# VectorE adds the attention mask, products move in front of the output products, and TensorE multiplies constants in two idle stretches

### What does this kernel compute?

```python
scores = jnp.einsum('bhsk,bhtk->bhst', qq, kk) / scale
scores = jnp.where(causal_mask, scores, -jnp.inf)
att_dot = jax.nn.softmax(scores, axis=-1) @ vv
att_mem = sigma_q @ mem / (sigma_q @ z)
att = beta * att_mem + (1.0 - beta) * att_dot
out = att.reshape(Bsz, SEG, H * DV) @ Wo
```

### What does the change do?

VectorE adds the mask: once, after the normalisation, TensorE multiplies mask and permutation into bank 3 and VectorE copies the result to SBUF as fp32 (`mask_f`); in each head step VectorE adds it to the scores from PSUM, and maximum and subtraction then read SBUF. The mask product in `soft_scores` is gone. `transpose_x` goes batch by batch and waits for each batch alone; both column blocks are complete only with the last batch. Step 16 of the first half issues the q and k projection of step 18 (of the second half's second head) at its end, in front of the output products, and step 17 no longer does; of the cross attention's last four products two move behind the near products, in front of the output products, and ScalarE's two copies move with them, between two splits. TensorE multiplies constants: four 128 x 512 fp32 products of the memset tile `sigma` at the very start, two more after the first transposes, and four of the identity with x once the owners are known. Nobody reads these results.

```diff
@@ scalar
-            def cross_copy(part):
-
-                for i in range(4):
-                    n = part * 4 + i
+            def cross_copy(some):
+
+                for n in some:
+                    i = n % 4
...
-                    cross_copy(0)
+                    cross_copy(range(4))
                     near_weights(s.n)
-                    cross_copy(1)
+                    cross_copy(range(4, 6))
...
             split_att(HB)
+            cross_copy(range(6, 8))
             split_att(HB + 1)
@@ vector
             normalise(1)
+            dve.wait_ge(mask_mixed, 1)
+            dve.tensor_copy(mask_f[:, :], c.bank[3][:, 0:HB * SEG])
...
                 dve.wait_ge(soft_done, s.n + 1)
-                dve.tensor_reduce(row_max[:, :, :], soft_ps, AX.X, ALU.max).then_inc(max_ready, 1)
+                dve.tensor_tensor(shifted[:, :, :, :].rearrange("p j g t -> p (j g t)"), c.bank[2][:, 0:HB * SEG], mask_f[:, :],
+                                  ALU.add).then_inc(masked_ready, 1)
+                dve.wait_ge(masked_ready, s.n + 1)
+                dve.tensor_reduce(row_max[:, :, :], shifted[:, :, :, :], AX.X, ALU.max).then_inc(max_ready, 1)
                 dve.wait_ge(max_ready, s.n + 1)
-                dve.tensor_tensor(shifted[:, :, :, :], soft_ps, row_max[:, :, :].unsqueeze(3).to_broadcast([P, HP, 2, SEG]),
+                dve.tensor_tensor(shifted[:, :, :, :], shifted[:, :, :, :], row_max[:, :, :].unsqueeze(3).to_broadcast([P, HP, 2, SEG]),
                                   ALU.subtract).then_inc(shifted_ready, 1)
@@ tensor
             def transpose_x(half):
-                for k in range(KD):
-                    pe.wait_ge(xn_ready, (half + 1) * HB)
-                    for b in range(HB):
+                for b in range(HB):
+                    pe.wait_ge(xn_ready, half * HB + b + 1)
+                    for k in range(KD):
                         last = pe.transpose(c.bank[4 + k][:, b * S:(b + 1) * S],
                                             c.xn[:, half * HB + b, k * P:(k + 1) * P], c.ident[:, :])
-                    last.then_inc(xt_done, 1)
+                        if b == HB - 1:
+                            last.then_inc(xt_done, 1)
+
+            def keep_busy(times):
+
+                filled = sigma[:, :, :, :].rearrange("p a b t -> p (a b t)")
+                for _ in range(times):
+                    pe.matmul(c.bank[2][:, :], filled[:, 0:P], filled[:, 0:BANK], start=True, stop=True)
...
-                pe.matmul(c.bank[2][:, 0:HB * SEG], mixed_b[:, :], mask[:, :, :], start=True, stop=False,
-                          skip_group_check=True)
                 for b in range(HB):
...
-                                         start=False, stop=True, skip_group_check=True)
+                                         start=True, stop=True, skip_group_check=True)
...
+            pe.wait_ge(fills_ready, 1)
+            keep_busy(4)
             pe.wait_ge(consts_ready, 6)
-            pe.wait_ge(fills_ready, 1)
+            pe.matmul(c.bank[3][:, 0:HB * SEG], mixed_b[:, :], mask[:, :, :], start=True, stop=True).then_inc(mask_mixed, 1)
             transpose_x(0)
+            keep_busy(2)
...
             def step(s):
-                if not s.at(HALVES - 1, H - 1):
+                if s.at(HALVES - 1, H - 1):
+                    cross_products(range(4))
+                elif not s.at(HALVES - 1, 0):
                     next_half = s.half + 1 if s.at(s.half, H - 1) else s.half
                     project(s.n + 1, next_half, 1 - s.member, True)
-                else:
-                    cross_products(0)
...
                 else:
-                    cross_products(1)
+                    cross_products(range(4, 6))
...
                     linear_scores(s.n + 1)
+                if s.at(0, H - 1):
+                    project(s.n + 2, 1, s.member, True)
+                elif s.at(HALVES - 1, H - 1):
+                    cross_products(range(6, 8))
                 if s.at(s.half, H - 1):
                     output(s.half)
@@ tensor, expert phase
             pe.wait_ge(owner_known, 1)
+            for _ in range(4):
+                pe.matmul(c.bank[7][:, :], c.ident[:, :], c.x_sb[:, 0:2, :], start=True, stop=True)
             pe.wait_ge(picks_known, 1)
```

More of the change, by code:

```diff
@@ L167, in attention_phase @@
     mixed_b = sb("a_mixed_b", [P, P], BF16)
+    mask_f = sb("a_mask_f", [P, HB * SEG], F32)
     q_sb = qk[:, 0:TOK].rearrange("p (b t) -> p b t", b=HB)
@@ L200, in attention_phase @@
     soft_done, lin_done = sem("soft_done"), sem("lin_done")
+    mask_mixed, masked_ready = sem("mask_mixed"), sem("masked_ready")
     max_ready, shifted_ready, probs_ready = sem("max_ready"), sem("shifted_ready"), sem("probs_ready")
@@ L361, in near_weights @@
                 act.activation(weights_t[0:SEG, :, :, :], t_ps[0:SEG, :, :, :], ACT.Copy).then_inc(wt_near_ready, 1)
-            def cross_copy(part):
-                for i in range(4):
-                    n = part * 4 + i
-                    out = (c.v[:, 2 * i:2 * i + 2, :].rearrange("p b n -> p (b n)") if part
+            def cross_copy(some):
+                for n in some:
+                    i = n % 4
+                    out = (c.v[:, 2 * i:2 * i + 2, :].rearrange("p b n -> p (b n)") if n >= 4
                            else c.k_t[:, i // 2, (i % 2) * BANK:(i % 2 + 1) * BANK])
@@ L717, in output, with cross_products @@
                     last.then_inc(out_done, 1)
-            def cross_products(part):
+            def cross_products(some):
                 pe.wait_ge(kv_loaded, 32)
                 pe.wait_ge(v_ready, HALVES * H)
-                for i in range(4):
-                    n = part * 4 + i
+                for n in some:
+                    i = n % 4
                     if n >= 3:
                         pe.wait_ge(kv_copied, n - 2)
-                    if part == 0:
+                    if n < 4:
                         last = pe.matmul(c.bank[KV_BANKS[n % 3]][:, :], wkv[:, (i // 2) * P:(i // 2 + 1) * P],
```

### Where does the old version spend its time?

The page is one execution under the profiler, slowest core; times in us unless marked ns, Lnnn a source line. Parts: engine busy times, 40 slices in busy tenths (PEclk is TensorE's granted clock), DMA queues, the critical chain, the costliest instruction groups (busy, mean ns, idle before and its releaser), DMA issues. The chain is left out here.

```text
span 568.7 us, 11454 instructions
## 1 busy us (share of the span) xinstructions
PE 505.1 (89%) x4063; PEld 402.3 (71%) x4072; DVE 306.2 (54%) x703; ACT 301.3 (53%) x739; POOL 101.3 (18%) x125
## 2 busy tenths in 40 slices
PE   2989999998999999999898999998159999999970
PEld 1778888887998888888598777776125666666650
DVE  5376666665726666665384566665623323333334
ACT  4577777788317777776751588885103222212120
POOL 4110000013000000000001336450022332433320
PEclk9999999999899999999999999999559999999995
DMA  9411111122100111110000963210210111111117
GB/s 261 156 58 56 55 55 55 55 56 56 38 1 21 56 55 55 55 55 1 0 3 12 414 250 108 74 39 2 74 28 29 55 46 46 46 46 51 41 38 222
DMA packets 20689, 40.18 MB, mean 71 GB/s; under 512 B 2592, under 2 KB 10800, under 8 KB 19632
## 3 DMA queue, kind: packets, MB, share of 16 engines
q1 hardware_dynamic: 17808, 33.31, 17.5%
q0 software_dynamic: 2240, 6.04, 3.5%
q10 hardware_dynamic: 608, 0.39, 0.3%
HBM read 34.62 MB, written 5.11 MB: 70 GB/s over the span
## 5 line engine op out<-in xcount | busy, mean ns | idle before, releaser
L1561 PE MATMUL psum<-expert_w,e_x_cols 128*128 x184 | 88.1, 602 | 1.1 <-ACT e_x_cols L1393 1.1
L1406 ACT ACTIVATE e_inner_hi<-psum 128x512 fp32r<-128x512 f32 x23 | 13.7, 597 | 91.4 <-PE psum L1569 91.4
L651 PE MATMUL psum<-a_xt_hi,a_qk_hi 128*128 128x512 f32 x128 | 54.8, 428 | 2.3 <-DVE a_xt_lo L508 2.3
L651 PE MATMUL psum<-a_xt_lo,a_qk_hi 128*128 128x512 f32 x128 | 51.1, 399 | 0.0
L651 PE MATMUL psum<-a_xt_hi,a_qk_lo 128*128 128x512 f32 x128 | 50.9, 397 | 0.0
L1561 PEld LDWEIGHTS psum<-expert_w,e_x_cols 128*128 128x128 f32 x184 | 32.2, 194 | 25.1 <-issue 25.1
L963 ACT ACTIVATE x_probs<-psum,x_neg_max 128x128 f32<-128x128 f32 x128 | 45.3, 374 | 8.1 <-DVE x_neg_max L1021 8.1
L570 DVE COPY a_weights_t<-psum 64x256 f32<-64x256 f32 x32 | 13.7, 428 | 63.2 <-PE psum L766 63.2
L1508 DVE TENSOR_TENSOR e_inner_lo<-psum,e_inner_hi 128x512 fp32r<-128x512 f32 x23 | 15.9, 692 | 51.4 <-ACT e_inner_hi L1406 51.4
L780 PE MATMUL psum<-a_weights_t,a_v 64*128 64x64 f32 x256 | 34.9, 275 | 3.4 <-issue 2.5
L651 PE MATMUL psum<-a_wv_hi,a_xt_hi 128*128 128x256 f32 x128 | 36.1, 282 | 1.2 <-ACT a_v L388 1.2
(11 more groups left out here) (225 smaller groups left out, 1317.0 us busy)
## 6 DMA issues: line engine op xcount, KB each, us to landing
a_qk_raw<-in_wqk SPq DMA_DIRECT2D x32, 256.0 KB, 2.7
expert_w<-in_expert_w SPq DMA_DIRECT2D x8, 1024.0 KB, 12.4
a_wv_raw<-in_wv SPq DMA_DIRECT2D x17, 256.0 KB, 2.8
x_xn_t<-in_expert_wo SPq DMA_DIRECT2D x8, 512.0 KB, 3.5
x_sb<-in_x SPq DMA_DIRECT2D x2, 512.0 KB, 4.8
x_k_t<-in_wo SPq DMA_DIRECT2D x1, 1024.0 KB, 11.0
x_v<-in_wo SPq DMA_DIRECT2D x1, 1024.0 KB, 13.1
xn_dram<-xn SPq DMA_DIRECT2D x1, 1024.0 KB, 4.4
```

The lines of the kernel that those rows point to most:

```text
L651: last = pe.matmul(out, pick_l(left[a], k), pick_r(right[b], k), start=start and n == 0, stop=n == 3 * KD - 1, skip_group_check=not start)
L1406: act.activation(inner_hi[:, slot, :, :], t_ps, ACT.Copy).then_inc(t_ready, 1)
L1561: last = pe.matmul(h_ps[slot][i], x_cols[:, slot, k, :], c.expert_w[:, bass.ds(at + (i * KD + k) * M, M)], start=k == 0, stop=k == KD - 1)
```

### What were the times without the change?

| what | value |
|---|---|
| timed runs | 571.45, 570.67, 571.14 us; median 571.14 |
| the profiled execution | 570.46 us, its span 568.7 us |
| mean granted TensorE clock | 0.960 of full speed |
| busy: TensorE / weight loads / VectorE / ScalarE / GpSimd | 89% / 71% / 54% / 53% / 18% |
| attention, cross attention, experts | 0 to 311, 311 to 400, 400 to 569 us |

### What happened to the run time?

Faster: a run takes 1.0% less time than it did.

| | before | after |
|---|---|---|
| median of 16 runs each | 571.41 us | 567.07 us |
| lowest and highest | 570.45 and 574.68 us | 564.03 and 574.08 us |
| ratio, 95% interval | | 0.9899 [0.9872, 0.9926] |
| the profiled execution | 570.46 us, span 568.7 | 568.0 us, span 566.3 |
| mean granted TensorE clock in it | 0.960 | 0.958 |

The kernel is faster by about 1%, 5.8 us by the ratio. The single times of the change scatter more than those of before: eight lie between 564.0 and 566.1 us, one (the profiled one) at 568.0, seven between 572.2 and 574.1. With all 16 runs on each side the medians differ by 4.3 us.

The account below looks back on a forecast made before the run. The loop was taken as bound by transposes, ScalarE's copy and near products, not TensorE's queue. Terms 0.9 - 0.75 - 2.7 - 1.7 - 1.3 = -5.55 gave 564.9 from the profiled 570.46; with 0.68 for the median, 565.6 us, range 562.6 to 568.4.

Parts of the forecast that it names:

- The mask in the loop: Head loop: removing TensorE's mask products gains 0, since they lie in the shadow of ScalarE's copy.
- The rival by which the mask pays: Head loop: TensorE sets the step, so 5.8 us more go, giving 559.8; chance 0.08.
- VectorE's addition: Head steps: the added mask operation delays ScalarE where it has no idle cover; +0.9 us, bounds 0 and 3.4.
- The start: First projection: constants warm the array, but the clock may fall again before it; -0.75 us, bounds -1.55 and 0.
- End of the first half: Before the first output products: the moved projection fills TensorE's 1.88 idle and holds the clock; -2.7 us.
- The exposed wait for x: After the first half: following values wait for VectorE's last addition, about 0.7 us no longer hidden by the projection.
- End of the second half: Before the second output products: two moved cross products fill 1.7 of 2.27 idle; -1.7 us, bounds -0.9 and -2.0.
- The experts: First expert products: constants raise the clock, gaining 1.8 less 0.5 delay; -1.3 us, bounds -1.8 and +0.2.
- They are in the shadow of L361, whose start depends on the transposes alone, so I take 0: Head loop: 29 mask products are hidden behind ScalarE's copy of half the transposed weights, so removal gains 0.

Follow-up runs that it names:

- e3_no_expert: The change without the four products of constants ahead of the first expert; median 567.33 us, ratio 0.993 to the kernel before.
- e5_mask_only: The kernel before with only the mask addition moved to VectorE; median 573.81 us, ratio 1.0017 to the kernel before.
- e1_mask_pe: The change with the mask product back on TensorE in every head step; median 565.92 us, ratio 0.9887 to the kernel before.
- e2_no_start: The change without both groups of constant products at the start; median 572.8 us, ratio 0.9968 to the kernel before.
- e11_again: The change unaltered, run again for a second profile; median 566.98 us, ratio 0.9888 to the kernel before; profiled run 577.69 us.
- e4_no_moves: The change with the moved projection and the two moved cross products back in their old places; median 570.44 us, ratio 0.9975 to the kernel before.
- e8_best: The change with mask product back on TensorE, second start filler doubled, six constant products in each of three waits; median 565.55 us, ratio 0.9873 to before.

### Why was the prediction right, and where it wasn't?

The forecast was 565.6 us, with 562.6 to 568.4; the median is 567.07, and the change by the ratio -5.8, against the sum of -5.55; by the medians of all 16 runs it is -4.3, so the agreement with the ratio owes something to the five long runs that it leaves out. By its steps:

- **The mask in the loop, 0.** Right in time: 78.80 for eleven steps with the product on TensorE, 78.43 to 78.82 with the mask on VectorE. The near products start 0.10 after ScalarE's copy before and after. The rival by which the mask pays is refuted for this loop. The Trainium skill (Perfetto Trace Analysis, the section on identifying performance opportunities) has it that kernels generally improve where their most-contended engine does. In this loop that isn't seen: work was taken off the engine that is busy for 89% of the span, and the step stayed.
- **VectorE's addition, +0.9.** Right: 0.91 from the 14th to the 17th softmax, and as forecast in two of the three steps (+0.44, 0 and +0.47). L539 takes 424 ns, the subtraction L544, which now reads SBUF, 425; L536 read PSUM and took 424. The trace doesn't show the saving that the Trainium skill (VectorE: DVE Perf Modes, the section on the TRN2 errata) would give for reading SBUF in place of PSUM.
- **The start, -0.75 between -1.55 and 0.** The clock did both. From the first projection product to the second softmax it is 19.77 before, 18.85 in e3_no_expert, where the clock held, and 20.35 in the profiled run of the change, where it fell. So the gain is 0.92 or a loss of 0.58. (The second softmax of e3_no_expert is 1.51 sooner than before, but 0.59 of that is when the projection began. Its start varies from 12.43 to 13.11 over the profiles with the arrival of the first weights, whose first split by ScalarE is at 9.93 before and at 9.21 in e3_no_expert, and e5_mask_only, without the constants, has 12.68.) The addition is in these numbers twice, ahead of the first softmax and in the first head step: without it, in e1_mask_pe, the first softmax comes 12.02 after the first product, with it, in e3_no_expert, 12.32, and the next 6.08 and 6.53 later. The forecast counted it once, at 0.45. That comes out nearly right, because the last step gives 0.45 back, which it didn't see.
- **End of the first half, -2.7.** Measured -2.61, and -2.50 by undoing it. The exposed wait for x was 0.5 (forecast 0.7).
- **End of the second half, -1.7.** Measured -1.62 by undoing it; the -2.07 of the table has the 0.45 in it that the last step gives back.
- **The experts, -1.3.** Measured -0.96 in the two first profiles, -0.81 by undoing it. The products' 1.5 came in full; the first tile was 0.54 later in spite of its faster transposes, so the delay was 0.8, not 0.5: the fillers ended at 420.3 in the old count (418.30 + 1.96, the counting products being 1.96 sooner), not at 419.9. It varies: over the profiles with these fillers the stretch to the second tile is 19.7 to 20.1, but 20.71 in e2_no_start, where the clock rose later, and without them 20.8 to 21.5.
- **What the sum left out.** The step that went wrong is "They are in the shadow of L361, whose start depends on the transposes alone, so I take 0": the step's time is the same, but without the product the clock falls in places where it held. The fall in the first head step costs 2.9 in the profiled run (10.10 against 7.20); the one behind step 30 costs 6.6 to 7.7 before the output products and, in e11_again, 2.4 after. The prediction weighed a falling clock only where it saw idle time, at the start, at the first output products and at the experts. These falls strike only some executions, and that is why the median still lies in the range: nine of 16 runs are at 568.0 or below, seven at 572.2 or above. The middle of the eight lowest is 564.7, 0.9 below the forecast; the median is 1.5 above it. With one more long run in place of a short one it would have left the range, so a part of this is luck.

Other differences between the first two profiles aren't terms: 0.9 less between the second output products and the router, of which 0.7 are the last gate products (2.72 against 3.42), where the clock fell later into them; and 0.5 more at the end.

Still open: the runs of before between 573 and 575.7 us, some of them in every comparison, were never profiled, nor was one of 1368.59 us. They are 2 to 4 us above the others, less than the 9 that the fall behind step 30 costs. Nor was it tried whether the wait or the missing product in step 30 matters more; with the product back in every step, or with the three waits filled, no run was long. Why the same waits end in a fall in one execution and not in another, no run shows.

### What carries over to other kernels?

Price a product by the starts of what follows it and not by the idle column: the mask product cost TensorE 0.20 of issue and the step nothing. Such a product can still hold the clock (with it, or a filler in its place, none of 36 runs was long), so before taking it away look for the steps with the least other work, and look at more than one execution. Moving needed products into an idle stretch paid in full here (2.5 and 1.6 us); constants paid 1.9 where the clock held through the products behind them and 0.4 or less where it fell among these. With the longer filler, which leaves 0.26 idle or less, it held in all five profiles; with the shorter one it fell in two of six.

### What did the runs show of the hardware?

- The same waits don't always end the same. Ahead of the second output products the clock held after 2.27 idle in the profile of before and fell after 2.27 in e4_no_moves and e5_mask_only. The waits of 0.25 and 1.16 or 1.17 in step 30 were followed by a fall in three of seven profiles. Ahead of the first projection, in six profiles with the shorter filler, it fell after 2.03 and 2.09 and held after 1.29, 1.61, 1.67 and 1.77.
- At 0.50 it can stay for 20 us although TensorE is busy throughout: 13.00 of 13 us from 277 to 290 in e11_again. The falls behind the two idle times of e4_no_moves and the one in the cross phase of e8_best lasted 3.4.
- The granted clock of a profile can read 1.00 at the start while TensorE is slow: 1.00 from 13 to 17 us in before, with products 0.44 apart that are 0.23 apart later.
- Stages without a fall repeat to 0.04 us, but for the loop: its eleven steps took 78.43 to 78.52 in three executions and 78.67 to 78.82 in the others. All three short ones are of kernels without the mask product on TensorE, but the change itself has 78.44 and 78.82, so 0.4 us there between two profiles mean nothing.
